# A fused decoder layer on one core: first chain reordered, query parts laid out by part, memset in wider elements, key copies read piecewise, value products paired

## The diff under test

The parts of the query, the selection matrix and the key rows change their order inside a head's 48 rows from (channel, part) to (part, channel). The key parts are stored to HBM once (three parts) and read back by 24 small copies instead of 4. The preset of `kx` is written as 4-byte elements. In the first chain ScalarE takes the first exponential earlier, and TensorE does the output projection of batch 0 ahead of the six products that copy the first two head pairs' keys; several products use other banks, and bias rows are multiplied in earlier. Clock-keeping products stand between the first scores. In the loop, the scores of pair r+2 follow the transposed scores, and the two value products of a pair stand one behind the other in the first half. `later` moves some small products of the expert stage a few units back.

```
-        later = {0: "o6", 1: "o7", 5: "att2_t1", 9: "wo1", 12: "b20", 16: "x2_t1", 20: "gate1", 27: "comb_t1",
+        later = {1: "o6", 5: "o7", 9: "att2_t1", 13: "wo1", 16: "b20", 20: "x2_t1", 24: "gate1", 30: "comb_t1",
                  41: "fin0", 48: "b21"}
         def q_cols(b):
-            return qx[...].rearrange("p t h (d c) -> p (t h) d c", c=PARTS)
+            return qx[...].rearrange("p t h (c d) -> p (t h) c d", c=PARTS)
@@ sync
-            sp.dma_start(stored[:, 0:3, :], kparts[:, 0:3, :]).then_inc(heads_done, 16)
-            sp.dma_start(stored[:, 3:5, :], kparts[:, 0:2, :]).then_inc(heads_done, 16)
-            sp.dma_start(stored[:, 5:6, :], kparts[:, 0:1, :]).then_inc(heads_done, 16)
+            sp.dma_start(stored[:, 0:3, :], kparts[:, :, :]).then_inc(heads_done, 16)
             for b in range(B):
-                for s in range(2):
-                    sp.dma_start(kx[48 rows of half s, b, first:PAIRS, :], by_head[s][...])
+                for c in range(PARTS):
+                    for s in range(2):
+                        sp.dma_start(kx[8 rows of part c, half s, b, first:PAIRS, :], by_head[s, KPART[c]][...])
@@ scalar
             key_part(0, 0)
             key_part(0, 1)
+            self_exp(0)
             key_part(1, 0)
-            self_exp(0)
             key_part(1, 1)
             key_part(2, 0)
+            take("att_t0", att_t[:, 0:S], turn[:, 0:S])
             key_part(2, 1)
-            take("att_t0", att_t[:, 0:S], turn[:, 0:S])
+            take_context(0)
+            take_context(1)
+            (bv_col taken)
             (keys of the first two pairs taken, head_taken)
-            take_context(0)
-            (bv_col taken)
             self_exp(1)
-            take_context(1)
+            take_mask(0)
             take("x1_t0", x1_t[:, 0:S], turn[:, 0:S])
-            (both masks taken)
+            take_mask(1)
@@ tensor
+            bias_row(bank[3], "out_b")
             tiles_t(turn, att, 0).then_inc(turn_full, 1)
+            keep_clock(2, bank[2])
+            product(bank[3], att_t[:, 0:S], cl("out_w"), P, True).then_inc(turn_full, 1)
             (six products of the first two pairs' keys, head_ready)
-            bias_row(turn, "out_b")
-            product(turn, att_t[:, 0:S], cl("out_w"), P, True).then_inc(turn_full, 1)
             (bv, mask transposes)
-            keep_clock(6, bank[4])
+            bias_row(bank[7], "bq")
             tiles_t(turn, x1, 0).then_inc(turn_full, 1)
-            keep_clock(2, bank[4])
-            bias_row(turn, "bq")
-            product(turn, x1_t[:, 0:S], cl("wq"), P, True).then_inc(turn_full, 1)
-            keep_clock(8, bank[4])
+            keep_clock(2, bank[3])
+            product(bank[7], x1_t[:, 0:S], cl("wq"), P, True).then_inc(turn_full, 1)
+            keep_clock(7, bank[0])
...
             scores(0, 0)
+            keep_clock(3, turn)
             scores(0, 1)
+            keep_clock(4, turn)
             scores(1, 0)
+            keep_clock(4, turn)
...
             for r in range(LAST):
+                scores_t(r, 0)
                 if r + 2 < LAST:
                     scores(r + 2, 0)
-                scores_t(r, 0)
...
                 if r >= 2:
                     values(r // 2 - 1, 2 * (r % 2))
+                    values(r // 2 - 1, 2 * (r % 2) + 1)
+                scores_t(r, 1)
                 if r + 2 < LAST:
                     scores(r + 2, 1)
-                scores_t(r, 1)
...
-                if r >= 2:
-                    values(r // 2 - 1, 2 * (r % 2) + 1)
@@ vector
-            dve.memset(kx[:, :, :, :], -1.0).then_inc(kx_base, 1)
+            dve.memset(kx[:, :, :, :].rearrange("p b a n -> p (b a n)").bitcast(F32), MINUS_ONE_TWICE).then_inc(kx_base, 1)
```

More of the change, by code:

```diff
@@ L37 @@
 RAW = 5
-RING = 3
+KPART = (0, 1, 2, 0, 1, 0)
+MINUS_ONE_TWICE = -(1.0 + 0xBF80 / 2.0 ** 23)
 LN_EPS = 1e-5
@@ L276, in q_cols @@
         def q_cols(b):
-            return qx[:, 2 * b:2 * b + 2, :, 2:2 + KROWS].rearrange("p t h (d c) -> p (t h) d c", c=PARTS)
+            return qx[:, 2 * b:2 * b + 2, :, 2:2 + KROWS].rearrange("p t h (c d) -> p (t h) c d", c=PARTS)
         def flat_heads(t):
@@ L298, in _ @@
             sp.wait_ge(kpart_ready, 2 * 3)
-            sp.dma_start(stored[:, 0:3, :], kparts[:, 0:3, :]).then_inc(heads_done, 16)
-            sp.dma_start(stored[:, 3:5, :], kparts[:, 0:2, :]).then_inc(heads_done, 16)
-            sp.dma_start(stored[:, 5:6, :], kparts[:, 0:1, :]).then_inc(heads_done, 16)
-            sp.wait_ge(heads_done, 16 * 3)
+            sp.dma_start(stored[:, 0:3, :], kparts[:, :, :]).then_inc(heads_done, 16)
+            sp.wait_ge(heads_done, 16)
             sp.wait_ge(kx_base, 1)
-            by_head = heads.rearrange("(a s) d j (u n) -> s (d j u) a n", s=2, u=2)
+            by_head = heads.rearrange("(a s) d j (u n) -> s (j u) d a n", s=2, u=2)
             for b in range(B):
-                for s in range(2):
-                    first = 0 if b else 2
-                    sp.dma_start(kx[TROWS * s + 2:TROWS * s + 2 + KROWS, b, first:PAIRS, :].bitcast(F32),
-                                 by_head[s][:, first:PAIRS, b * SK // 2:(b + 1) * SK // 2]).then_inc(kx_rows[b], 16)
+                for c in range(PARTS):
+                    for s in range(2):
+                        first, at_ = 0 if b else 2, TROWS * s + 2 + D * c
+                        sp.dma_start(kx[at_:at_ + D, b, first:PAIRS, :].bitcast(F32),
+                                     by_head[s, KPART[c]][:, first:PAIRS, b * SK // 2:(b + 1) * SK // 2])\
+                            .then_inc(kx_rows[b], 16)
             for m in range(2 * EX):
@@ L367, in _ @@
             by_row = sel[:, :, :, :].rearrange("p j a (s r) -> p j (a s) r", s=2)
-            by_row = by_row[:, :, :, 2:2 + KROWS].rearrange("p j n (d c) -> p j n d c", c=PARTS)
+            by_row = by_row[:, :, :, 2:2 + KROWS].rearrange("p j n (c d) -> p j n c d", c=PARTS)
             unit = ident[:, 0:4 * D].rearrange("p (n d) -> p n d", d=D)
             for j, c in ((0, 0), (0, 3), (0, 5), (1, 1), (1, 4), (2, 2)):
-                pool.tensor_copy(by_row[:, j, :, :, c], unit).then_inc(sel_ready, 1)
+                pool.tensor_copy(by_row[:, j, :, c, :], unit).then_inc(sel_ready, 1)
             pool.wait_ge(in_mask, 16)
@@ L410, in split_q1 @@
                 pool.wait_ge(a_free, a_no["q1"] + 1)
[L411 to L414, removed]
+                link(pool.tensor_copy(cols_16[:, :, 0:3, :], heads_f.unsqueeze(2).broadcast_to([P, 2 * H, 3, D])))
+                link(pool.tensor_tensor(rest, heads_f, cols_16[:, :, 0, :], ALU.subtract))
+                link(pool.tensor_copy(cols_16[:, :, 3:5, :], rest.unsqueeze(2).broadcast_to([P, 2 * H, 2, D])))
+                pool.tensor_tensor(cols_16[:, :, 5, :], rest, cols_16[:, :, 3, :], ALU.subtract).then_inc(qx_by_g, 1)
             inv_sqrt(1, 0)
@@ L513, in _ @@
             key_part(0, 1)
+            self_exp(0)
             key_part(1, 0)
-            self_exp(0)
             key_part(1, 1)
             key_part(2, 0)
+            take("att_t0", att_t[:, 0:S], turn[:, 0:S])
             key_part(2, 1)
-            take("att_t0", att_t[:, 0:S], turn[:, 0:S])
+            take_context(0)
+            take_context(1)
+            act.wait_ge(bv_ready, 1)
+            act.activation(bv_col[:, :], bank[5][:, 0:1], ACT.Copy).then_inc(bv_taken, 1)
             act.wait_ge(kx_base, 1)
@@ L525, in _, with take_mask @@
                     .then_inc(head_taken, 1)
-            take_context(0)
-            act.wait_ge(bv_ready, 1)
-            act.activation(bv_col[:, :], bank[3][:, 0:1], ACT.Copy).then_inc(bv_taken, 1)
             self_exp(1)
-            take_context(1)
-            take("x1_t0", x1_t[:, 0:S], turn[:, 0:S])
-            for half in range(2):
+            def take_mask(half):
                 act.wait_ge(mt_ready, half + 1)
                 act.activation(mbias_t[:, 2 * half:2 * half + 2, :].rearrange("p k q -> p (k q)"),
-                               bank[3 + 2 * half][:, :], ACT.Copy).then_inc(mt_taken, 1)
+                               bank[4 + half][:, :], ACT.Copy).then_inc(mt_taken, 1)
+            take_mask(0)
+            take("x1_t0", x1_t[:, 0:S], turn[:, 0:S])
+            take_mask(1)
             def swap_masks(half):
@@ L545, in _ @@
             act.wait_ge(turn_full, full("q0"))
-            act.activation(q16[:, :, :, 0], flat_heads(turn[:, 0:S]), ACT.Copy).then_inc(q_high, 1)
+            act.activation(q16[:, :, 0, :], flat_heads(bank[7][:, 0:S]), ACT.Copy).then_inc(q_high, 1)
             act.wait_ge(q_high, 1)
-            act.activation(q16[:, :, :, 1:3], q16[:, :, :, 0:1].broadcast_to([P, 2 * H, D, 2]), ACT.Copy)\
+            act.activation(q16[:, :, 1:3, :], q16[:, :, 0:1, :].broadcast_to([P, 2 * H, 2, D]), ACT.Copy)\
                 .then_inc(qx_by_a, 1)
             act.wait_ge(q_mid, 1)
```

(50 more changed lines are left out.)

## The program it belongs to

```
x = layernorm(x + self_attn(x))                       # per position, softmax over the 2 batch entries
q = (x @ wq.T + bq), k = ctx @ wk.T + bk, v = ctx @ wv.T + bv      # split into 16 heads of 8
scores = where(mask == 0, -1e9, q @ k^T / sqrt(8));  a = softmax(scores) @ v
x = layernorm(x + a @ wo.T + bo)
out = sum over 8 experts: combine[e] * (gelu(x @ w1[e] + b1[e]) @ w2[e] + b2[e]);  plus a shared expert
x = layernorm(x + out + shared)
```

## Baseline

| | before |
|---|---|
| median of 3 runs | 179.75 us (179.09 to 183.19) |
| the profiled execution's own time / its span | 178.75 us / 177.0 us |
| mean granted TensorE clock | 0.953 |
| busy: TensorE, VectorE, ScalarE, GpSimd | 85%, 75%, 63%, 46% |
| chain that ended last | PE 50%, DVE 20%, issue 13%, ACT 8%, POOL 7% |
| first products of the loop's scores (line 777) | at 31.65 us |
| first expert product | about 98 us |

### One profiled run, no edit

The page is one execution under the profiler, slowest core; times in us unless marked ns, Lnnn a source line. Parts: engine busy times, 40 slices in busy tenths (PEclk is TensorE's granted clock), DMA queues, the critical chain, the costliest instruction groups (busy, mean ns, idle before and its releaser), DMA issues.

```text
span 177.0 us, 3855 instructions
## 1 busy us (share of the span) xinstructions
PE 149.9 (85%) x1260; PEld 96.4 (54%) x1260; DVE 133.4 (75%) x373; ACT 110.9 (63%) x247; POOL 82.1 (46%) x130
## 2 busy tenths in 40 slices
PE   6991995479797999999999985999895999999950
PEld 5461475133342333333433454987784999899930
DVE  4998285686967688888695806578999678889972
ACT  2144547825758586876849785766654588788800
POOL 7094010000469743547363643378565355555621
PEclk9999699858999999999999999999999699999996
DMA  6830879700020423221222204300000150100001
GB/s 165 310 143 21 335 170 184 258 2 0 0 63 2 122 59 83 82 79 63 59 59 63 59 6 123 116 2 0 4 0 0 55 182 8 31 4 0 0 0 30
DMA packets 7348, 13.01 MB, mean 74 GB/s; under 512 B 713, under 2 KB 2850, under 8 KB 7330
## 3 DMA queue, kind: packets, MB, share of 16 engines
q1 hardware_dynamic: 7330, 12.79, 24.6%
HBM read 10.93 MB, written 1.85 MB: 72 GB/s over the span
## 4 chain that ended last, share of the span: by engine, by line
PE 50%; DVE 20%; issue 13%; ACT 8%; POOL 7%; POOLq 0%; DVEq 0%; ACTq 0%
PE bank L918 7%; PE bank L933 7%; PE bank L815 7%; PE bank L797 5%; PE bank L777 5%; PE bank L803 5%; DVE h_parts L1264 3%; PE bank L678 3%; DVE kx L1017 2%; DVE region_j L1133 2%; PE bank L671 2%; PE bank L666 2%; POOL h_parts L441 2%; DVE region_m L1255 2%; PE bank L725 1%
## 5 line engine op out<-in xcount | busy, mean ns | idle before, releaser
L1133 DVE CUSTOM_DVE_ANT_0 region_j<-bank,mbias 128x512 bf16<-128x512 f32 x64 | 41.5, 688 | 11.3 <-PE bank L777 11.3
L568 ACT ACTIVATE region_p<-bank 128x512 f32<-128x512 f32 x64 | 34.8, 600 | 19.4 <-PE bank L803 19.2
L933 PE MATMUL bank<-h_parts,split 128*128 128x256 f32 x216 | 39.0, 290 | 1.7 <-POOL h_parts L441 1.4
L918 PE MATMUL bank<-x_parts,split 128*128 128x256 f32 x216 | 38.7, 291 | 0.0
L933 PEld LDWEIGHTS bank<-h_parts,split 128*128 128x128 f32 x216 | 31.6, 195 | 3.2 <-POOL h_parts L441 2.1
L918 PEld LDWEIGHTS bank<-x_parts,split 128*128 128x128 f32 x216 | 31.4, 195 | 1.2 <-issue 0.8
L396 POOL TENSOR_TENSOR split<-raw,split 128x512 fp32r<-128x512 f32 x18 | 23.3, 1293 | 6.4 <-ACT split L490 6.3
L612 ACT ACTIVATE region_p<-bank,col 128x256 f32<-128x256 f32 x36 | 16.7, 467 | 8.7 <-PE bank L918 8.5
L612 ACT ACTIVATE region_m<-bank,col 128x256 f32<-128x256 f32 x36 | 16.7, 466 | 7.1 <-PE bank L918 7.1
L441 POOL TENSOR_TENSOR h_parts<-region_p,h_parts 128x256 fp32r<-128x256 f32 x18 | 14.0, 776 | 14.3 <-DVE h_parts L1264 12.6
L441 POOL TENSOR_TENSOR h_parts<-region_m,h_parts 128x256 fp32r<-128x256 f32 x18 | 14.0, 778 | 13.6 <-DVE h_parts L1264 13.6
(11 more groups left out here) (147 smaller groups left out, 249.6 us busy)
## 6 DMA issues: line engine op xcount, KB each, us to landing
raw<-w SPq DMA_DIRECT2D x18, 256.0 KB, 2.7
region_p<-weights SPq DMA_DIRECT2D x8, 256.0 KB, 3.8
heads<-region_p SPq DMA_DIRECT2D x1, 768.0 KB, 3.3
kx<-heads SPq DMA_DIRECT2D x2, 384.0 KB, 7.9
region_p<-ctx_w SPq DMA_DIRECT2D x1, 640.0 KB, 5.9
kx<-heads SPq DMA_DIRECT2D x2, 288.0 KB, 4.6
region_m<-mask SPq DMA_DIRECT2D x1, 512.0 KB, 7.2
heads<-region_p SPq DMA_DIRECT2D x1, 512.0 KB, 4.2
```

What stands on the lines that cost most here:

```text
L568: act.activation(pt[:, (2 * r + s) % (2 * GH), 512 * j:512 * j + 512], a_bank(("T", r, j, s))[:, :], ACT.Exp, scale=HEAD_SCALE).then_inc(a ...
L918: mm = pe.matmul(bank[u % 4][:, 0:S], lhs[2 * o][:, w], rhs[:, b, :], start=(k == 0), stop=(k == 2))
L933: mm = pe.matmul(down_bank(n)[:, 0:S], lhs[2 * o + 1][:, w], rhs[:, u % 4, :], start=(hc == 0 and k == 0), stop=(hc == HC - 1 and k == 2))
L1133: dve.tensor_tensor_reduce(junk[:, n % 4, :], v_bank(("S", r, q, s))[:, :], mbias[:, q, :], 1.0, LOWEST, ALU.add, ALU.max, rowmax[:, 2 * b ...
```

## Measured

Faster: a run takes 4.4% less time than it did.

The changed kernel takes 171.34 us (median of 4 runs, 170.55 to 173.03); the kernel before, with one run more, 181.3 us (179.09 to 183.19). The ratio is 0.956 with an interval of 0.943 to 0.970: faster. The kernel before varies more from run to run than the changed one, and the ratio leaves disturbed runs out, so it need not be the quotient of the medians.

What follows compares the result with a forecast made beforehand. One serial chain was taken to bound the time before the head-pair loop, TensorE inside it (busy 7.27 of 7.40 us per two pairs). Savings of 2.9 + 1.6 + 1.8 + 1.0 = 7.3 us gave 172.5 us, range 169.5 to 176.3.

Steps and rivals of the forecast that it cites:

- The preset of the keys: First chain: presetting kx as 4096 instead of 8192 elements frees VectorE near 6.0 us; of 3.4 us some 2.9 count.
- time per element, whatever its size: Preset of kx: GpSimd's similar bf16 and f32 preset times suggest a price per element, so 4096 elements take about 3.44 us.
- The output projection ahead of the key copies: First chain: six key copies, 2.56 us, and two bias rows leave the output projection's way; 1.6 us net saved.
- Query parts in one piece: First chain: contiguous query-part writes fall from 1.19 to about 0.5 us; three such steps in a row give 1.8 us.
- Filled waits in the first scores: First scores, granted clock 0.69: products that fill TensorE's waits may give back about 1 us.
- I count these as cancelling: Loop: joined value products' saved switching offsets crowded scores with three banks for maxima; at worst 0.5 us lost per two pairs.
- counter-case: Loop: uneven score order stalls TensorE 0.8 us per two pairs, 6 in all; f32 preset saves nothing; about 182 us.
- The 24 reads of the keys: Key reads: they take longer to issue but are needed only by the third pair; the weights behind them have slack.

## Looking back

### Why the prediction was right, and which of its steps failed

The main cause of the outcome is the chain ahead of the loop. The first scores come at 24.46 us instead of 31.65, and these 7.2 us are nearly all of the 8.0 us by which the profiled span fell. The forecast was 172.5 us (169.5 to 176.3), from 7.3 us saved ahead of and at the start of the loop; 171.34 us were measured. The direction and the place were right, but the sum came out by luck as well. Ahead of the loop 6.3 us were forecast and 7.2 measured; in the loop 1.0 was to be gained and 1.05 was lost; the expert stage, put at nothing, gave 1.9.

**The preset of the keys, 2.9 us forecast, about 3.1 measured in the traces and 2.0 in the times.** In the kernel before, with this line alone changed, the first scores came 3.1 us earlier in one trace against one; over all runs the ratio was 0.989 (0.982 to 0.995), some 2.0 us (0.8 to 3.2). The step from "time per element, whatever its size" is borne out: 6.88 us for 8192 elements, 3.47 us for 4096. The Trainium skill, "VectorE: DVE Perf Modes", section "Zero memsets can be issued as uint32 (trn2)", says that a memset takes one cycle per element whatever the dtype; the two rows agree, here with a value that isn't zero. The way was not the predicted one, and here luck came in. VectorE then waits for the bias row until 6.4 to 7.0 us, which leaves some 1.5 us by the attention's transposes, half of what was forecast. Another 1.3 us came from six key copies that took 1.29 instead of 2.56 us. The granted clock there was 0.78 before, behind a wait of 2.4 us of TensorE, and 1.00 with the preset changed. The prediction did not have this term, and it is not the same in every execution: with the changed kernel's second value product moved back, an edit that stands behind them, the same six copies took 1.80 us and the clock was 0.50 just ahead of them.

**The output projection ahead of the key copies, 1.6 us forecast, 1.9 measured.** With preset and part order in place but the old order of the chain, 11.05 us went from the attention's transposes to the first scores; with the new order 9.15. The 1.9 us are those of the whole reordering, with its bias rows, banks and ScalarE's order; no run takes the projection alone.

**Query parts in one piece, 1.8 us forecast, 1.76 measured.** With the preset changed, 12.81 us went from the attention's transposes to the first scores without the new layout and 11.05 with it. The writes of ScalarE, 1.07 and 1.19 us in the kernel before, took 0.39 and 0.42 us. The Trainium skill, "SBUF — State Buffer", section "Door 1: The DMA port swizzle", tells of 16-byte lines, and that an access which crosses to a new line pays. Before, neighbouring 2-byte elements lay 12 bytes apart; now eight lie together. The durations agree with that, though no run here varied the distance. The prediction left out that the second query, split by GpSimd inside the loop, gains as well: 0.84 us.

**Filled waits in the first scores, 1.0 us forecast.** In the changed kernel this failed. Without the clock-keeping products its loop was only 0.25 us longer, and the stretch up to the first transposed scores was not longer at all. That this stretch fell from 6.1 to 4.8 us comes mostly from the loop's first step: with the fill in place but scores ahead of transposed scores again, it took 5.8 us, since TensorE then waited 0.9 us for a score bank. With the old loop order the term may hold: there the beginning of the loop took 17.45 us at a granted clock of 0.80 without the fill and 16.00 us at 1.00 with it and the new first chain. How much of these 1.45 us is the fill's stays open.

**"I count these as cancelling" for the loop.** This step failed, and it was the largest. The prediction set the saving of joined value products against the crowding of the score banks and allowed a loss of 0.5 us per two head pairs at worst; two pairs take 8.3 us instead of 7.4, a loss of 0.9. With only the second value product put back behind the second scores they take 7.44 us and the kernel 167.12 us; the stretch from the first scores to the last transposed ones is 4.85 us shorter. The gain of pairing was real, 0.13 us per pair (0.99 instead of twice 0.56). But a pair's negative maxima come 2.25 us after its last scores, and the second value product had run in that time; now both stand ahead of the scores. The prediction named a stall of 0.8 us per two pairs as its counter-case, but it put it down to three score banks, where the last wait runs through row maxima and GpSimd. Putting scores behind transposed scores, the other half of the loop's change, saves 1.4 us in the same stretch (64.45 against 65.81 us), by one trace each. So the new loop order as a whole cost 3.5 us (69.30 against 65.81). The loop lost only 1.05 against the kernel before, since 2.4 us were gained in it elsewhere: some 1.0 with preset and layout and 1.5 in its beginning, at the higher clock.

**The expert stage was not priced.** Placing a few small products later gave 2.4 us. With the old places and all else changed, the kernel took 173.82 us and its stage 77.7 instead of 75.2 us. TensorE waited 2.2 us for VectorE to finish a head group's output, a wait that was there in the trace before. Of the 2.4 us only 1.0 is waiting, as other waits grew when this one went; 1.4 is TensorE's slower clock, 0.58 for 4.1 us behind the wait. In the kernel before the clock did not fall there, and the products up to the next transpose took 3.1 instead of 4.6 us. With the old places the stage took 76.2 to 77.7 us in four kernels, with the new ones 75.2 to 75.4 in four. So the gain is 0.8 to 2.5 us, and the slower clock is up to 1.5 of that.

**The 24 reads of the keys** cost nothing on the chain, as forecast: with them and the old loop order two pairs took 7.4 us, as before.

### What to carry to other kernels

Work on an engine that is 98% busy in a loop can still be the cover of a latency: before two of its pieces are joined to save their switching, follow the chain from the piece behind them to the next result it needs, and see what stood there. Joining saved 0.13 us per pair of products and opened a wait of over 0.4 us. Where a serial chain leads into such a loop, count every engine's first free moment: a preset whose result is needed only much later held the engine that the chain began on. And look for single long waits in the stages the change "only moves". Removing one of 2.2 us, with the slow clock behind it, gave 2.4 us; eleven clock-keeping products gave 0.25 in this loop.

### What the hardware showed

- The row of a preset begins late. Its engine was free at 0.91 us; the wait ahead of the row fell from 1.66 to 0.80 us as the elements were halved, just as the row did (6.88 to 3.47 us). Wait and row together are 8.54 and 4.27 us, which is 1.04 ns for each element; from the row alone one reads 0.84.
- A shorter wait of TensorE ahead of a stretch can be worth as much as the work it waited for: with the preset alone changed, six unchanged key copies fell from 2.56 to 1.29 us, the two levels of the clock (1.2 and 2.4 GHz). The same wait does not always bring the lower level: behind a wait of 2.2 us in the expert stage the granted clock was 0.58 and 0.59 for some 4 us in two kernels and stayed at 1.00 in two others. And one program can show both: the six copies took 1.29 us in four kernels with the same start, whose key-part waits were 0.3 to 1.0 us, and 1.80 us in a fifth, behind a wait of 1.7 us.
- The start of the first chain moved by up to 1.1 us from kernel to kernel without a cause in the program: the attention's transposes stood between 15.04 and 16.16 us in five kernels whose program up to there is the same. Pieces of the chain were therefore judged by stretches within one trace. Even such a stretch varied once: from these transposes to the first scores went 9.14 to 9.16 us in four of the five and 10.44 in the one with the lower clock.
